# A decoder layer whose feed-forward part is made with features on the partitions and 16-bit transposes

### What does this kernel compute?

```python
x = layernorm(x + linear_attention(x))          # elu(q)+1, elu(k)+1, cumulative sum, Wo, biases
x = layernorm(x + cross_attention(x, ctx, ctx)) # 32 query heads of 16, 8 key heads, softmax
x = layernorm(x + ffn(x))

def h_bitlinear(x, w):                  # fwht: Walsh-Hadamard transform over the last axis
    xq = act_quant(fwht(x))             # round(x * 127 / max|x|) per token
    wq = weight_quant(w)                # round(w / mean|w|), clipped to -1, 0, 1
    return einsum('bsh,oh->bso', xq, wq)
ffn(x) = h_bitlinear(silu(h_bitlinear(x, w_gate)) * h_bitlinear(x, w_up), w_down)
```

### What does the change do?

- Gate and up: the ternary weights become the stationary operand, 128 features at a time, and the 128 tokens the moving one, so that results lie with features on the partitions: 128 matmuls of 128 columns per tile where there were 32 of 512. The transpose c_dT and its copy on ScalarE are gone.
- The scale of a token is now along the free axis. GpSimd makes a diagonal matrix of the scales (d_diag), TensorE spreads it over the partitions (d_S), and VectorE multiplies the gate result by it (c_gate on VectorE) before ScalarE's Silu, which now works in place. The scale of up goes into the later scales.
- Tile 1 takes the way of butterflies (c_fly), without c_Z and c_zT; only tile 3 keeps them.
- Rounding adds MAGIC + 0x4040, so that the low 16 bits of each float32 hold the integer as a pattern of a normal bfloat16; d_qx and c_q transpose those 16 bits (every second bfloat16) and read PSUM as int16.
- The raw down weights go to `ffn_mem`, so their load waits for the gate's ternary weights and the feed-forward part of the first tiles waits for theirs; the sums of absolute values write into an own buffer `junk`. `OT` is doubled.
- Wk is loaded in two pieces, not four; the columns of sequence 1 in one. All lists of steps are ordered anew, with 120 filling matmuls where there were 100.

```diff
+        junk = sb("junk", [P, QF], FP8)
...
+        OT2 = sb("OT2", [P, NG, P])
+        OT_of = [OT, OT2]
...
-        sil = sb("sil", [P, 2, F // 2])
+        diag = [sb(f"diag{p}", [P, P]) for p in range(2)]
+        srow = [sb(f"srow{p}", [P, P]) for p in range(2)]
...
-        raw_ff = [ffn_mem, up_mem, up_mem]
+        raw_ff = [ffn_mem, up_mem, ffn_mem]
...
-            "sp": """l_k.0@0 l_xT.0@0 l_k.2@0 l_xT.0@1 l_k.3@0 l_k.1@0 l_v@0 l_xT.1@0 l_q@0 l_ff.0.0@0 l_ff.0.2@0 l_ff.0.1@0 l_ctx@0
+            "sp": """l_xT.0@0 l_k.0@0 l_v@0 l_q@0 l_xT.1@0 l_k.1@0 l_ctx@0 l_ff.0.0@0 l_ff.0.1@0 l_bo@0 l_ctx@1 l_xT.0@1 l_o@0
...
+            "pe": """x_k.0@0/0 x_v.0@0/3 x_v.1@0 x_q.0@0/1 x_v.2@0 x_q.1@0 x_k.1@0 x_k.2@0 x_k.3@0 x_v.3@0 x_kst@0/2 x_q.2@0 x_q.3@0
...
-            return i % 2 == 1
+            return i in (3,)
...
+        def half_of(v, p, k):
+
+            return v[p][:, FC // 2 * k:FC // 2 * (k + 1), :].rearrange("p c t -> p (c t)")
+
+        def low_bits(v):
+
+            return v.bitcast(BF16).rearrange("p (t two) -> p t two", two=2)[:, :, 0]
...
-                    half = slice(DC // 2 * k, DC // 2 * (k + 1))
+                    half = slice(DC // 2 * k, DC // 2 * (k + 1)) if n == 0 else slice(0, DC)
                     sp.dma_start(xT[n][:, half, :], x_cols[n][:, half, :]).then_inc(xT_loaded[n][k], 16)
 
                 def l_k(self, n, c):
-                    sp.dma_start(wT["k"][:, c, :], wk[:, c, :]).then_inc(w_in["k"][c], 16)
...
-                    sp.wait_ge(tern_made, QUARTERS + k + 1)
+                    sp.wait_ge(tern_made, k + 1)
...
+                    o = region("qx", i).bitcast(BF16)
                     for c in range(DC):
-                        last = tr(region("qx", i)[:, c * P:(c + 1) * P], hx[p][:, c * P:(c + 1) * P], ident[:, :])
+                        last = tr(o[:, c * P:(c + 1) * P], low_bits(hx[p][:, c * P:(c + 1) * P]), ident16[:, :])
                     fill_ends(last, "qx", i)
+
+                def d_S(self, i):
+
+                    p, r = i % 2, i // 2
+                    fill_begins(pe, "S", i)
+                    after(pe, diag_made[p], r)
+                    fill_ends(mm(region("S", i)[:, 0:P], ones, diag[p][:, :], start=True, stop=True), "S", i)
...
-                    for k in range(2):
-                        f0 = j * F // 2 + k * 512
+                    for f in range(FC // 2):
+                        f0 = j * F // 2 + f * P
                         for c in range(DC):
-                            last = mm(region(u, i)[:, k * 512:(k + 1) * 512], qxT[p][:, c, :], w[:, c, f0:f0 + 512],
+                            last = mm(region(u, i)[:, f * P:(f + 1) * P], w[:, c, f0:f0 + P], qxT[p][:, c, :],
                                       start=c == 0, stop=c == DC - 1)
...
-                def c_dT(self, i, k):
-                    p, r = i % 2, i // 2
-                    u = f"dT{k}"
+                def transform(self, i, u, k, ready, matrix):
+
                     fill_begins(pe, u, i)
-                    if not on_tensor(i):
-                        after(pe, fly[p], r)
-                    else:
-                        after(pe, d_made[p], r, k + 1)
+                    after(pe, *ready)
                     for c in range(FC // 2):
-                        last = tr(region(u, i)[:, c * P:(c + 1) * P], act_d[p][:, FC // 2 * k + c, :], ident[:, :])
-                    fill_ends(last, u, i)
-
-                def transform(self, i, u, k, ready, matrix):
-
-                    fill_begins(pe, u, i)
-                    after(pe, *ready, k + 1)
-                    for c in range(FC // 2):
-                        last = mm(region(u, i)[:, c * P:(c + 1) * P], act_e[i % 2][:, FC // 2 * k + c, :], matrix[:, :],
+                        last = mm(region(u, i)[:, c * P:(c + 1) * P], act_d[i % 2][:, FC // 2 * k + c, :], matrix[:, :],
                                   start=True, stop=True)
                     fill_ends(last, u, i)
 
                 def c_Z(self, i, k):
 
-                    self.transform(i, f"Z{k}", k, (dT_made[i % 2], i // 2), had)
+                    self.transform(i, f"Z{k}", k, (d_made[i % 2], i // 2, k + 1), had)
...
-                        self.transform(i, f"H{k}", k, (dT_made[i % 2], i // 2), had)
+                        self.transform(i, f"H{k}", k, (fly[i % 2], i // 2), had)
                     else:
-                        self.transform(i, f"H{k}", k, (zT_made[i], 0), had_across)
+                        self.transform(i, f"H{k}", k, (zT_made[i], 0, k + 1), had_across)
...
+                    o = region(u, i).bitcast(BF16)
                     for c in range(FC // 2):
-                        last = tr(region(u, i)[:, c * P:(c + 1) * P], act_d[p][:, FC // 2 * k + c, :], ident[:, :])
+                        last = tr(o[:, c * P:(c + 1) * P], low_bits(act_d[p][:, FC // 2 * k + c, :]), ident16[:, :])
...
+                    nc.scalar.activation(junk[:, :], quarter(m, k), ACT.Abs, accum_out=absum[:, i:i + 1],
...
-                    nc.scalar.activation(hx[p], region("hx", i)[:, 0:D], ACT.Identity, bias=MAGIC, scale=sc[:, p, 3:4])\
+                    nc.scalar.activation(hx[p], region("hx", i)[:, 0:D], ACT.Identity, bias=MAGIC + OFFSET, scale=sc[:, p, 3:4])\
...
-                    nc.scalar.activation(qxT[p], region("qx", i)[:, 0:D].rearrange("p (c t) -> p c t", c=DC), ACT.Copy,
-                                         bias=-MAGIC).then_inc(qxT_made[p].sem, 1)
+                    nc.scalar.activation(qxT[p], region("qx", i).bitcast(I16)[:, 0:D].rearrange("p (c t) -> p c t", c=DC), ACT.Copy,
+                                         bias=-float(OFFSET)).then_inc(qxT_made[p].sem, 1)
+
+                def d_S(self, i):
+                    p = i % 2
+                    unit_filled(act, "S", i)
+                    copy(srow[p][:, :], region("S", i)[:, 0:P]).then_inc(srow_made[p].sem, 1)
 
                 def c_gate(self, i, j):
                     p, r = i % 2, i // 2
-                    if j == 0:
-                        after(act, xscale[p], r)
-                    else:
-                        after(act, d_made[p], r, j)
-                    unit_filled(act, f"gate{j}", i)
-                    nc.scalar.activation(sil[:, p, :], region(f"gate{j}", i), ACT.Silu, scale=sc[:, p, 4:5])\
-                        .then_inc(sil_made[p].sem, 1)
-
-                def c_dT(self, i, k):
-                    p = i % 2
-                    unit_filled(act, f"dT{k}", i)
-                    copy(act_e[p][:, FC // 2 * k:FC // 2 * (k + 1), :],
-                         region(f"dT{k}", i).rearrange("p (c t) -> p c t", c=FC // 2)).then_inc(dT_made[p].sem, 1)
...
-                    nc.scalar.activation(down_half(p, k), region(f"q{k}", i), ACT.Copy, bias=-MAGIC)\
+                    nc.scalar.activation(down_half(p, k), region(f"q{k}", i).bitcast(I16), ACT.Copy, bias=-float(OFFSET))\
...
-                    dve.wait_ge(tern_made, QUARTERS)
+                    dve.wait_ge(tern_made, 2 * QUARTERS + QUARTERS // 2 * (p + 1))
...
+                def c_gate(self, i, j):
+
+                    p, r = i % 2, i // 2
+                    unit_filled(dve, f"gate{j}", i)
+                    if j == 0:
+                        after(dve, srow_made[p], r)
+                    nc.vector.tensor_tensor(
+                        act_d[p][:, FC // 2 * j:FC // 2 * (j + 1), :], region(f"gate{j}", i).rearrange("p (c t) -> p c t", c=FC // 2),
+                        srow[p][:, :].rearrange("p (o t) -> p o t", o=1).broadcast_to([P, FC // 2, P]), ALU.mult)\
+                        .then_inc(gs_made[p].sem, 1)
 
                 def c_up(self, i, j):
 
                     p, r = i % 2, i // 2
                     unit_filled(dve, f"up{j}", i)
                     after(dve, sil_made[p], r, j + 1)
-                    nc.vector.scalar_tensor_tensor(
-                        out=act_d[p][:, FC // 2 * j:FC // 2 * (j + 1), :].rearrange("p c t -> p (c t)"),
-                        in0=region(f"up{j}", i), scalar=sc[:, p, 5:6], in1=sil[:, p, :],
-                        op0=ALU.mult, op1=ALU.mult).then_inc(d_made[p].sem, 1)
+                    v = half_of(act_d, p, j)
+                    nc.vector.tensor_tensor(v, region(f"up{j}", i), v, ALU.mult).then_inc(d_made[p].sem, 1)
...
+                def d_diag(self, i):
+
+                    p, r = i % 2, i // 2
+                    after(pool, xscale[p], r, 5)
+                    nc.gpsimd.tensor_scalar(diag[p][:, :], ident[:, :], sc[:, p, 4:5], None, ALU.mult).then_inc(diag_made[p].sem, 1)
```

More of the change, by code:

```diff
@@ L17 @@
 FP8 = mybir.dt.float8e4
+I16 = mybir.dt.int16
 AX_X = mybir.AxisListType.X
@@ L23 @@
 MAGIC = 1.5 * 2.0 ** 23
+OFFSET = 0x4040
 class Signal:
@@ new lines, in decoder_layer @@
+            "pe": """x_k.0@0/0 x_v.0@0/3 x_v.1@0 x_q.0@0/1 x_v.2@0 x_q.1@0 x_k.1@0 x_k.2@0 x_k.3@0 x_v.3@0 x_kst@0/2 x_q.2@0 x_q.3@0
```

(58 more changed lines are left out.)

72 lines of the change are left out of this document (42 added, 30 removed).

### Where does the old version spend its time?

How to read it: one execution, slowest core, us unless ns; L and a number is a source line. 1 busy time by engine, 2 the same in 40 slices (tenths; PEclk the granted TensorE clock), 3 DMA queues, 4 the chain that set the end, 5 groups by cost and what they waited for, 6 DMA issues and landing times.

```text
span 241.1 us, 4301 instructions; the slowest of 8 cores (235.4 to 241.1 us)
## 1 busy us (share of the span) xinstructions
PE 221.8 (92%) x1770; PEld 161.5 (67%) x1770; DVE 161.0 (67%) x256; ACT 147.6 (61%) x159; POOL 49.4 (21%) x38
## 2 busy tenths in 40 slices
...
GB/s 134 270 373 344 316 317 244 333 221 11 62 178 183 349 186 127 94 55 0 5 3 0 3 3 1 3 0 3 0 3 3 0 1 0 90 0 0 3 0 87
DMA packets 9429, 24.15 MB, mean 100 GB/s; under 512 B 1337, under 2 KB 5305, under 8 KB 7490
## 3 DMA queue, kind: packets, MB, share of 16 engines
...
q10 hardware_dynamic: 162, 0.08, 0.1%
...
## 4 chain that ended last, share of the span: by engine, by line
PE 68%; DVE 12%; ACT 9%; DMA 4%; issue 3%; POOL 1%; SPq 1%; POOLq 0%; DVEq 0%; ACTq 0%
PE psum L556 16%; PE psum L686 9%; PE psum L715 9%; PE psum L582 6%; PE psum L637 5%; PE psum L621 4%; DVE mneg L1073 4%; DMA OT<-in_x_cols 4%; ACT downT L801 3%; PE psum L757 3%; PE psum L707 3%; PE psum L747 2%; PE psum L603 2%; PE psum L666 2%; ACT prob L769 2%
## 5 line engine op out<-in xcount | busy, mean ns | idle before, releaser
L1073 DVE TENSOR_REDUCE mneg<-psum 128x4 f32<-128x1024 f32 x32 | 37.7, 1213 | 0.7 <-PE psum L603 0.6
L556 PE MATMUL psum<-OT,w_mem 128*128 128x256 f32 x96 | 26.7, 436 | 3.9 <-DMA OT<-in_x_cols 3.9
L556 PEld LDWEIGHTS psum<-OT,w_mem 128*128 128x128 f32 x96 | 20.7, 223 | 8.1 <-DMA OT<-in_x_cols 4.3
L766 ACT ACTIVATE ffn_mem<-psum 128x1024 f32<-128x1024 f32 (+1 forms) x20 | 18.2, 939 | 12.1 <-PE psum L730 4.6
L556 PE MATMUL psum<-x_mem,w_mem 128*128 128x256 f32 x96 | 23.7, 408 | 1.3 <-DMA x_mem<-in_x_cols 1.3
L556 PEld LDWEIGHTS psum<-x_mem,w_mem 128*128 128x128 f32 x96 | 19.5, 206 | 4.4 <-issue 1.5
L1209 POOL TENSOR_SCALAR up_mem<-up_mem,winv 128x2048 f32<-128x2048 f32 x8 | 16.1, 2025 | 18.2 <-DVE winv L1005 18.2
L621 PE MATMUL psum<-w_mem,kst 98*128 98x512 bf16 x64 | 18.3, 381 | 1.5 <-ACT up_mem L769 0.8
L1149 DVE TENSOR_TENSOR ffn_mem<-ffn_mem 128x1024 f32<-128x1024 f32 x16 | 18.8, 1218 | 0.1
L603 PE MATMUL psum<-kst,w_mem 96*128 96x256 bf16 x128 | 18.3, 273 | 0.5 <-ACT prob L769 0.3
L983 DVE TENSOR_REDUCE ds<-psum 128x1 f32<-128x1024 f32 x8 | 9.8, 1224 | 13.2 <-PE psum L715 13.1
...
## 6 DMA issues: line engine op xcount, KB each, us to landing
...
```

Source lines behind the costliest of these rows:

```text
L556: mm(region(u, n)[:, e * L:(e + 1) * L], wT[w][:, c, e * P:(e + 1) * P], xT[n][:, c, :], start=c == 0 and e % (BANK // L) == 0, stop=False ...
L766: return nc.scalar.activation(dst, src, ACT.Copy)
L1073: nc.vector.tensor_reduce(mneg[:, i % 2, :].rearrange("p (a c) -> p c a", c=DC)[:, g % DC, head_span(g)], region(u, i).rearrange("p (h t) ...
```

### What were the times without the change?

| | us |
|---|---|
| median of 3 runs | 240.95 (240.44 to 241.68) |
| profiled execution, its own time | 242.91 |
| span of its slowest core (core 5) | 241.1 |
| TensorE busy | 221.8 (92%) |
| weight loads of TensorE busy (beside its matmuls) | 161.5 (67%) |
| VectorE busy | 161.0 (67%) |
| ScalarE busy | 147.6 (61%) |
| GpSimd busy | 49.4 (21%) |
| mean granted TensorE clock | 0.960 |

### What was predicted before the run?

TensorE was taken to bound the kernel nearly everywhere the change acts; about 11.6 us less TensorE work, with 3 us taken back for VectorE and the start, gave 232.5 us from 241.1 us, range 226.5 to 239.5 us.

### Did it help?

The kernel now needs 3.6% less time.

| | before | after |
|---|---|---|
| median, us | 241.31 (240.44 to 242.14, 4 runs) | 232.12 (231.25 to 233.48, 4 runs) |
| ratio | | 0.9638, 95% interval 0.9588 to 0.9688 |
| profiled execution: its own time / span of its slowest core | 242.91 / 241.1 | 233.48 / 231.4 |

What follows compares the result with a forecast made beforehand.

Steps and rivals of the forecast that it cites:

- transposes to features first: The c_dT transposes on TensorE, which the change removes: 7.8 us of TensorE's work was to leave.
- second transform: Tile 1's c_Z on TensorE, a quarter of the 64 transforms behind L715: 3.8 us was to leave.
- rounding transposes: 80 transposes on TensorE going from float32, 0.13 us each, to 16 bits at 0.065 us: 5.2 us less.
- TensorE bounds the kernel: TensorE, busy 221.8 of 241.1 us, sets the time nearly everywhere the change acts; its work was to fall about 11.6 us.
- second transpose: Tile 1's c_zT on TensorE, 16 transposes at about 0.13 us: 2.1 us was to leave.
- Gate and up in 128-column matmuls: 128 matmuls per tile on TensorE at 0.065 us, 8.3 us against 7.08 us: 5 us more over four tiles.
- The rival that feared exposed weight loads: Gate and up matmuls at 0.12 us each, weight loads unhidden: 33 us more, kernel about 254 us; chance of slower 0.08.
- Spreading the scale: d_S on TensorE, spreading the token scales over the partitions: about 1 us added.
- more filling matmuls: 20 more filling matmuls on TensorE: 1.3 us added.
- 3 us back for VectorE and for the start: Part of the 11.6 us lost to VectorE's added 19.5 us and to value and query weights wanted early: 3 us.

### Why was the prediction right in its sum, and wrong in some of its terms?

**The main cause.** The kernel was bound by TensorE, and the change takes work off it: the float32 transposes to features first (7.8 us), the second transform and transpose of tile 1 (7.6 to 3.8 us and 4.1 to 2.0 us), and two fifths of the rounding transposes' time (10.7 to 6.2 us). TensorE's busy time on the median core fell from 221.4 to 208.5 us, its idle time rose from 16.5 to 19.9 us, and the span fell by 9.3 us; the kernel went from 241.3 to 232.1 us (ratio 0.9638, 0.9588 to 0.9688). Single parts showed it: leaving only the transposes to features first, with their copies on ScalarE, out of the old kernel gave a ratio of 0.977, making only the rounding transposes 16-bit gave 0.9878, and putting 8.3 us of float32 transposes back into the changed kernel, with nothing for ScalarE, gave back 2.7% (6.1 us). About two thirds to three quarters of each of these three pieces was found in the time, with intervals of 15 to 28% of the piece either way. The two single parts add up to 3.5%; what else the change does (the exchange in tile 1 against the spread scales, 20 filling matmuls, the loads and lists) nets to about nothing, within some 2 us, not because each is nothing: putting tile 1 back on matmuls cost 8.9 us in the changed kernel, 5.8 us of it TensorE's work. The loads and the new lists were not tried by themselves.

**TensorE bounds the kernel, so its sum is the forecast: right.** The forecast was 11.6 us less work, 3 us taken back, 232.5 us; measured were 12.9 us less, 3.4 us taken back, and 232.12 us. That the figures lie so close is in part luck. By group, as the forecast counted, 14.8 us left, so its sum was 3.2 us short, mostly by the price of gate and up; and 5.6 of those 14.8 us, not 3, did not reach the time. The two errors nearly cancelled.

**Transposes to features first 7.8, second transform 3.8, second transpose 2.1, rounding transposes 5.2 us: right but for the last,** which was 4.5 us (10.7 to 6.2). The first three are TensorE groups read as busy time over count; for the last the forecast took 0.065 us for a 16-bit transpose, and in runs of four and eight they took 6.2 / 80 = 0.078 us.

**Gate and up in 128-column matmuls cost 5 us more: wrong.** They cost 0.2 us more: 15.1 + 15.3 us busy after, 15.1 + 15.1 before. The step that failed is the price of one, 0.065 us, read from a burst of 11 filling matmuls that took 0.72 us. In a stream of 128 they took 7.32 us, 0.057 us each, against 7.08 us for the 512-column form of the same tile, whose 32 took 0.221 us each. The burst of eleven carries a start-up in its mean. Its own record in the timeline is 0.79 us, of which the first matmul's way through the array is 0.22 us, and (0.79 - 0.22) / 10 is 0.057 us, the price of the stream:

```profile
136.78 0.79 PE L280 MATMUL psum<-ident 128*128 128x128 bf16 x11
```

By these pieces a tile's gate and up cost 0.24 us more, 1 us at most over four tiles. The rival that feared exposed weight loads (0.12 us each, given as 254 us; with the prices of the forecast it comes to 255 us, and to about 257 us with the spread scales and the filling matmuls) did not come near: the 512 loads are there, at 98 ns each, but beside the matmuls. The weight loads of up, and those of a float32 transform for comparison:

```profile
L712 PEld LDWEIGHTS psum<-ffn_mem,upT 128*128 128x128 fp8e4 x256 | 14.7, 98 | 0.2 <-issue 0.2
L729 PEld LDWEIGHTS psum<-had,ffn_mem 128*128 128x128 f32 x128 | 14.8, 192 | 0.9 <-issue 0.6
```

A load of 8-bit weights took 98 ns from start to end where a float32 one took 192 ns. The Trainium skill, page "TensorE: Matmul & The Clock Gate", section "Weight-path perf modes — Fast Weight Load (FWL) and DoubleRow", says that weights are loaded in the fast way when there are 128 of them and their type is not float32; the two rows agree with that. The same page's section "Back-to-back issue gap" gives about 81 ns for each pair of load and 128-column matmul in a sustained stream and about 131 ns for 512 columns. By that, gate and up would have gone from 4.2 to 10.4 us a tile (an estimate from that page: 32 at 131 ns, 128 at 81 ns). This trace has 57 and 221 ns, and the measurement decides.

**Spreading the scale about 1 us, more filling matmuls 1.3 us: a little low,** 1.7 and 1.5 us. By group the change takes 14.8 us off TensorE, more than the 12.9 us of the busy total, because neighbouring groups overlap and each counts the overlap: all groups of TensorE added up are 244.6 us before and 229.6 us after (medians of the cores), the busy totals 221.4 and 208.5 us. So 2.0 us of what the groups lost was overlap and not TensorE's time.

**3 us back for VectorE and for the start: the size was right, the culprit was wrong.** VectorE got 9.6 us of gate multiplies and 9.4 us more of butterflies, and the busy total rose by 16.2 us on the median core (159.9 to 176.1). But cutting 14.5 us of it out of the changed kernel, all waits kept, moved the ratio by 0.15% (0.9% either way) and TensorE's idle time from 19.7 to 20.0 us. VectorE's work went into time that it had free: 13.79 of 30 us busy behind 150 us before, 28.62 us after. The idle time that TensorE did gain is not at the start either, but in the first matmuls of the cross attention (queries against keys, L603 before, L621 after). These are TensorE's longest waits for loads and the new ones for ScalarE on the slowest core (us in total, times, longest), first before, then after:

```profile
PE psum L556 <- DMA OT<-in_x_cols: 3.9, 1, 3.9
...
PE psum L556 <- DMA x_mem<-in_x_cols: 1.3, 1, 1.3
```

```profile
PE psum L574 <- DMA w_mem<-in_L_attn_Wk: 3.7, 1, 3.7
PE psum L621 <- DMA w_mem<-x_mem: 1.5, 1, 1.5
...
PE psum L639 <- ACT OT L781: 1.0, 1, 1.0
...
PE psum L621 <- DMA w_mem<-r: 0.6, 1, 0.6
```

The start did change its culprit: TensorE waited mostly for the first columns of x before, and waits mostly for the key weights now, less for the value weights, hardly for the query weights. But it did not get dearer. The first projections waited 5.2 us on the slowest core before and 3.7 us after, 3.5 and 2.9 us in the mean of the eight cores. The cross attention's first matmuls waited 0.7 us in the mean before and 3.9 us after, 1.8 us of it for the stacked queries (x_stack), whose copies by DMA these matmuls read. That is nearly all of the gain in idle time. What delays them (the loads' new order, the lists) was not tried.
